# Two of eight batch pairs projected from shifted copies of x, the bias inside each batch's projection, new instruction lists

## What was changed

Pair 0 and pairs 3 to 7 keep the convolution. Their convolved x goes, batch by batch, into a tile whose other 64 partitions hold 1/64; the weight `mix` has the centred linear weight in one half and the centred bias rows (64 times the bias, plus the embedding) in the other, so one product per tile gives projection and bias. The third tap is done in two halves of 64 partitions for that.

Pairs 1 and 2 have no convolution: x is loaded three times, shifted by one column (`xa` low and high half, `xb`), and multiplied by weights scaled by the taps (`w01`, `w2b`), two products per tile. The bias product, its bf16 rounding on GpSimd and the block-diagonal weight go. The attention weights Wq and Wk are centred on VectorE ahead of one product, in place of three products in turn. EPS is added to the square sum of batches 0 to 5 through the bias of the square. The lists of all engines are in a new order.

The core of the diff (declarations, the later parts of the lists and the changed waits of other helpers are left out):

```diff
+    x_batches = x.rearrange("(k h) c t -> k c h t", h=2)
...
-                src = (bank_x[0], bank_nt)[b]
+                src = (bank_x[0], bank_s[0])[b]
                 return src[0:H, a * D:(a + 1) * D]
+            if k == 2:
+                return bank_at[0:H, n * D:(n + 1) * D]
...
+        xa = sb("xa", [128, 4, T + 1])
+        xb = sb("xb", [128, 4, T + 1])
...
             sp.dma_start(x_all[:, 0, 1:T + 1], x_pairs[0]).then_inc(landed_x[0], 16)
-            sp.dma_start(x_all[:, 1, 1:T + 1], x_pairs[1]).then_inc(landed_x[1], 16)
+            sp.dma_start(xa[0:C, 0:2, 1:T + 1], x_batches[1]).then_inc(landed_a[1], 16)
+            sp.dma_start(xb[0:C, 0:2, 0:T], x_batches[1]).then_inc(landed_b[1], 16)
+            sp.wait_ge(line_zeroed, 1)
+            sp.dma_start(line[0:1, :], rows).then_inc(landed_rows, 16)
             sp.dma_start(w_sb[:, 0:3 * D], weights[:, 0:3 * D]).then_inc(landed_w, 16)
-            for k in range(2, 5):
+            sp.dma_start(xa[0:C, 2:4, 1:T + 1], x_batches[2]).then_inc(landed_a[2], 16)
+            sp.dma_start(xa[C:, 2:4, 0:T], x_batches[2]).then_inc(landed_a[2], 16)
+            sp.dma_start(xb[0:C, 2:4, 0:T], x_batches[2]).then_inc(landed_b[2], 16)
+            for k in range(3, 5):
                 sp.dma_start(x_all[:, k, 1:T + 1], x_pairs[k]).then_inc(landed_x[k], 16)
...
-            def split_hi():
-                pool.wait_ge(cb_out, 1)
-                pool.tensor_copy(cb_rows[:, :], cb_sb[:, :]).then_inc(cb_hi_ready, 1)
-            def split_rest():
-                pool.wait_ge(cb_hi_ready, 1)
-                pool.tensor_tensor(cb_rest[:, :], cb_sb[0:64, :], cb_rows[0:64, :], ALU.subtract).then_inc(cb_rest_ready, 1)
-            def split_mid():
-                pool.wait_ge(cb_rest_ready, 1)
-                pool.tensor_copy(cb_rows[0:64, :], cb_rest[:, :]).then_inc(cb_mid_ready, 1)
-            def split_low():
-                pool.wait_ge(cb_mid_ready, 1)
-                pool.tensor_tensor(cb_rows[0:32, :], cb_rest[0:32, :], cb_rows[0:32, :], ALU.subtract)\
-                    .then_inc(cb_ready, 1)
+            def fill_shares(odd, lo, hi):
+                pool.memset(xc[odd][:, lo:hi, :], 1.0 / C).then_inc(shares_filled, 1)
...
-            def project_bias(k):
-                dst = x_bank(k)[0:H, :].rearrange("p (a d) -> p a d", d=D)
-                before = (0, 0, 1, 0, 4, 6, 10, 12)[k]
-                if before:
+            def late_and_on_time(b):
+                k = b // 2
+                if b == 2:
+                    pe.wait_ge(edges_zeroed, 2)
+                    pe.wait_ge(w01_ready, 1)
+                    pe.wait_ge(w01_late, 1)
+                pe.wait_ge(landed_a[k], 32)
+                for a in range(2):
+                    nc.tensor.matmul(x_tile(k, 2 * (b % 2) + a), xa[:, b - 2, 0:T].rearrange("c (p a) -> c a p", a=2)[:, a, :],
+                                     w01[:, :], start=(a == 0 and b % 2 == 0), stop=False)
+            def early_and_bias(b):
+                k = b // 2
+                if b == 2:
+                    pe.wait_ge(ones_ready, 1)
+                    pe.wait_ge(w2_ready, 1)
+                    pe.wait_ge(w2b_ready, 1)
+                pe.wait_ge(landed_b[k], 16)
+                for a in range(2):
+                    last = nc.tensor.matmul(x_tile(k, 2 * (b % 2) + a), xb[:, b - 2, 1:T + 1].rearrange("c (p a) -> c a p", a=2)[:, a, :],
+                                            w2b[:, :], start=False, stop=(a == 1 and b % 2 == 1))
+                last.then_inc(x_mm, 1)
+            def project(b):
+                k, odd = b // 2, b % 2
+                before = (0, 0, 0, 0, 4, 6, 10, 12)[k]
+                if before and not odd:
                     pe.wait_ge(x_scaled, before)
-                if k == 1:
-                    nc.tensor.matmul(dst, mean_w[:, 0:H], emb_c[:, :].unsqueeze(1).broadcast_to((128, 4, D)),
-                                     start=True, stop=True)
-                else:
-                    pe.wait_ge(shares_ready, 2)
-                    pe.wait_ge(cb_ready, 1)
-                    if k >= 4:
-                        pe.wait_ge(conv_ready, k + 1)
-                    nc.tensor.matmul(dst, shares_b[:, :], cb_rows[:, :].unsqueeze(1).broadcast_to((128, 4, D)),
-                                     start=True, stop=True)
-            def project_half(k, a):
-                pe.wait_ge(conv_ready, k + 1)
-                dst = x_bank(k)[0:H, 2 * a * D:2 * (a + 1) * D]
-                last = nc.tensor.matmul(dst, xc[:, k, :].rearrange("c (p a) -> c a p", a=2)[:, a, :], lin_blk[:, :],
-                                        start=False, stop=True, skip_group_check=True)
-                if a:
-                    last.then_inc(x_mm, 1)
-            def spread_constants():
-                pe.wait_ge(ones_row_ready, 1)
+                if k == 0:
+                    pe.wait_ge(shares_first, odd + 1)
+                if b == 0:
+                    pe.wait_ge(even_lin, 1)
+                    pe.wait_ge(even_rows, 1)
+                if b == 1:
+                    pe.wait_ge(odd_lin, 1)
+                    pe.wait_ge(odd_rows, 1)
+                pe.wait_ge(conv_ready, b + 1 if k == 0 else b - 3 if k == 3 else 2 * k - 2)
+                for a in range(2):
+                    last = nc.tensor.matmul(x_tile(k, 2 * odd + a), xc[odd][:, k, :].rearrange("c (p a) -> c a p", a=2)[:, a, :],
+                                            mix[:, odd, :], start=True, stop=True)
+                last.then_inc(x_mm, 1)
+            def spread_line():
                 pe.wait_ge(landed_rows, 16)
-                nc.tensor.matmul(bank_at[0:H, 0:3 * D], ones_row[:, :], rows_raw[:, :], start=True, stop=True).then_inc(rows_mm, 1)
-            def bias_row():
-                nc.tensor.matmul(bank_s[0][:, 0:D], mean_w[:, :], emb_c[:, :], start=True, stop=True)\
-                    .then_inc(cb_mm, 1)
+                pe.wait_ge(neg_ones_ready, 1)
+                nc.tensor.matmul(bank_nt[0:H, 0:3 * D], neg_ones[:, :], line[:, :], start=True, stop=True).then_inc(line_mm, 1)
             def qk_product():
-                pe.wait_ge(landed_w, 16)
-                nc.tensor.matmul(bank_s[1][:, 0:D], wq_t, wk_t, start=True, stop=True).then_inc(qk_mm, 1)
-            def qk_centre(n):
-                pe.wait_ge(cen_ready, 1)
-                pe.wait_ge(qk_step, n + 1)
-                nc.tensor.matmul(bank_s[1][:, (n + 1) * D:(n + 2) * D], (qk_raw, qk_half)[n][:, :], cen[:, :],
-                                 start=True, stop=True).then_inc(qk_mm, 1)
+                pe.wait_ge(qk_centred, 1)
+                nc.tensor.matmul(bank_s[1][:, 0:D], qk_c[:, 0, :], qk_c[:, 1, :], start=True, stop=True).then_inc(qk_mm, 1)
...
             pe.wait_ge(warm_ready, 2)
-            keep_warm(6)
-            spread_constants()
-            project_first(0)
-            bias_row()
-            project_first(1)
+            keep_warm(8)
+            project(0)
+            spread_line()
+            late_and_on_time(2)
+            project(1)
+            late_and_on_time(3)
+            early_and_bias(2)
+            early_and_bias(3)
             qk_product()
-            project_bias(1)
-            project_half(1, 0)
-            qk_centre(0)
-            project_half(1, 1)
+            late_and_on_time(4)
             wv_centre()
-            project_bias(3)
-            qk_centre(1)
-            project_bias(2)
-            project_half(2, 0)
-            project_half(2, 1)
+            early_and_bias(4)
+            late_and_on_time(5)
+            early_and_bias(5)
             turn_n1(0)
-            project_half(3, 0)
+            project(6)
+            fill()
+            fill()
             queries(0)
-            project_half(3, 1)
+            values(0)
+            project(7)
             turn_n1(1)
-            values(0)
             scores(0)
             queries(1)
             values(1)
-            project_bias(4)
-            project_half(4, 0)
...
+            def lin_mean():
+                act.wait_ge(landed_tok, 16)
+                nc.scalar.activation(junk[:, :], lin, ACT.Copy, scale=-1.0 / D, accum_out=neg_mean[:, :]).then_inc(mean_ready, 1)
+            def centre_lin():
+                act.wait_ge(mean_ready, 1)
+                nc.scalar.activation(mix[0:C, 0, :], lin[0:C, :], ACT.Identity, bias=neg_mean[0:C, :]).then_inc(even_lin, 1)
+            def mean_high():
+                act.wait_ge(high_rows, 1)
+                nc.scalar.activation(junk[C:, :], bias_rows[C:, :], ACT.Copy, scale=-1.0 / D, accum_out=rows_mean[C:, :])\
+                    .then_inc(high_mean, 1)
+            def centre_high():
+                act.wait_ge(high_mean, 1)
+                nc.scalar.activation(mix[C:, 0, :], bias_rows[C:, :], ACT.Identity, bias=rows_mean[C:, :]).then_inc(even_rows, 1)
+            def late_tap():
+                act.wait_ge(even_lin, 1)
```

(239 more changed lines are left out.)

391 lines of the change are left out of this document (179 added, 212 removed).

## The program it belongs to

```python
x_sp = depthwise_conv(x, conv_w, kernel 3, padding 1) + conv_b      # per channel, along time
x_mixed = einsum('btc,dc->btd', x_sp.T, lin_w) + lin_b + emb.mean(axis=0)
h = layernorm(x_mixed) * ln_g + ln_b
n = layernorm(h)                     # attention
QK = (n Wq)(n Wk)^T ; c0 = argmin(rowsum(QK[0]))
A = softmax(QK / 8) with row c0 set to 0 ; h = h + A (n Wv)
f = gelu(layernorm(h) tril(W1)^T + b1)
h = h + f tril(W2)^T + b2            # output 16 x 250 x 128
```

## Baseline

| | before |
|---|---|
| timed runs, us | 94.65, 98.89, 98.14 (median 98.14) |
| profiled execution, us | 94.91 |
| its span, us | 93.2 |
| TensorE busy in the span | 86.9 us (93%) |
| VectorE busy | 73.5 us (79%) |
| ScalarE busy | 70.7 us (76%) |
| GpSimd busy | 47.6 us (51%) |
| granted TensorE clock, mean | 1.0 of full speed |
| largest share of the chain of waits | TensorE 81% |

### Its profile

The page is one execution under the profiler, slowest core; times in us unless marked ns, Lnnn a source line. Parts: engine busy times, 40 slices in busy tenths (PEclk is TensorE's granted clock), DMA queues, the critical chain, the costliest instruction groups (busy, mean ns, idle before and its releaser), DMA issues.

```text
span 93.2 us, 2018 instructions
## 1 busy us (share of the span) xinstructions
PE 86.9 (93%) x568; PEld 74.3 (80%) x568; DVE 73.5 (79%) x291; ACT 70.7 (76%) x220; POOL 47.6 (51%) x70
## 2 busy tenths in 40 slices
PE   4999789999999999999999999999999999999920
PEld 1356667898999999999999999989996978877820
DVE  4338899996999799599998899699995595887530
ACT  2798699998999999799888938898649965526500
POOL 7108988657564454639529984542009204229200
PEclk9999999999999999999999999999999999999999
DMA  1891000000000000000000000000000003067353
GB/s 16 227 329 67 0 0 0 7 0 0 7 0 0 0 0 4 7 0 0 4 0 0 4 0 7 0 0 0 0 0 0 7 0 110 25 194 217 100 155 88
DMA packets 3845, 3.67 MB, mean 39 GB/s; under 512 B 425, under 2 KB 3834, under 8 KB 3834
## 3 DMA queue, kind: packets, MB, share of 16 engines
q1 hardware_dynamic: 3482, 3.23, 12.3%
q10 hardware_dynamic: 352, 0.30, 1.1%
HBM read 1.49 MB, written 2.05 MB: 38 GB/s over the span
## 4 chain that ended last, share of the span: by engine, by line
PE 81%; DVE 4%; POOL 3%; ACT 3%; DMA 3%; issue 1%; DVEq 0%; POOLq 0%
PE bank_o L520 15%; PE bank_s L495 15%; PE bank_at L507 8%; PE bank_pv L471 7%; PE bank_s L556 7%; PE bank_pv L480 7%; PE bank_nt L546 4%; PE bank_x L393 4%; PE bank_x L534 4%; PE bank_nt L460 4%; PE bank_pv L546 3%; DMA tok_w<-tok_dram 3%; POOL root_head L237 2%; PE bank_o L393 1%; PE bank_x L386 1%
## 5 line engine op out<-in xcount | busy, mean ns | idle before, releaser
L520 PE MATMUL bank_o<-pv,at_sb 125*125 125x129 f32 x128 | 16.8, 273 | 0.0
L263 POOL TENSOR_TENSOR root<-mv,neg_half 125x8 f32<-125x8 f32 (+2 forms) x6 | 7.7, 1281 | 16.9 <-DVE mv L1089 16.9
L520 PEld LDWEIGHTS bank_o<-pv,at_sb 125*125 125x125 f32 x128 | 15.7, 187 | 0.6 <-issue 0.5
L495 PE MATMUL bank_s<-n1t,pv 128*125 128x250 f32 x64 | 16.1, 374 | 0.0
L813 ACT ACTIVATE a<-bank_s,neg_max 125x250 f32<-125x250 f32 x32 | 13.3, 477 | 2.3 <-DVE neg_max L1065 2.3
L821 ACT ACTIVATE at_sb<-bank_at 125x500 f32<-125x500 f32 x16 | 9.5, 595 | 3.2 <-PE bank_at L507 2.7
L495 PEld LDWEIGHTS bank_s<-n1t,pv 128*125 128x125 f32 x64 | 10.8, 187 | 0.8
L287 POOL TENSOR_TENSOR h_all<-h_all,rows_sb 125x512 f32<-125x512 f32 x6 | 7.7, 1275 | 6.7 <-DVE h_all L1036 6.7
L293 POOL TENSOR_TENSOR hb_all<-h_all,rows_sb 125x512 f32<-125x512 f32 (+1 forms) x9 | 10.4, 1174 | 1.0 <-DVE h_all L1076 1.0
L256 POOL TENSOR_TENSOR root_all<-mv_all,neg_half 125x8 f32<-125x8 f32 (+1 forms) x6 | 9.3, 1542 | 3.3 <-DVE mv_all L1060 3.2
L1065 DVE TENSOR_REDUCE neg_max<-bank_s 125x2 f32<-125x500 f32 x16 | 10.7, 666 | 0.1
(11 more groups left out here) (142 smaller groups left out, 186.8 us busy)
## 6 DMA issues: line engine op xcount, KB each, us to landing
out_dram<-hb_all SPq DMA_DIRECT2D x7, 224.0 KB
x_all<-x_dram SPq DMA_DIRECT2D x8, 125.0 KB, 3.2
w_sb<-weights_dram SPq DMA_DIRECT2D x1, 192.0 KB, 3.9
out_dram<-hb_all SPq DMA_DIRECT2D x6, 26.0 KB
tok_w<-tok_dram ACTq DMA_DIRECT2D x1, 130.0 KB, 2.9
w_sb<-weights_dram SPq DMA_DIRECT2D x1, 128.5 KB, 3.4
out_dram<-hb_all ACTq DMA_DIRECT2D x1, 112.0 KB
out_dram<-hb_all SPq DMA_DIRECT2D x1, 112.0 KB
```

Of the source, the lines that this page charges most:

```text
L495: last = nc.tensor.matmul(s_ps[b % 2][:, a, :], p_sb(b)[:, a * H:(a + 1) * H], n1t[b % 2][:, :], start=True, stop=True)
L520: last = nc.tensor.matmul(o_ps[:, a, 0:DV], at_sb[:, c, a * H:(a + 1) * H], v_sb(b, c), start=(c == 0), stop=(c == 1))
```

## Expected

TensorE was taken as the bound from about 15 us; 0.9 + 0.2 - 0.2 = 0.9 us off the span of 93.2 gave 92.3, and 94.0 us with 1.7 us of execution beyond the span. Range 92.2 to 97.6 us.

## Measured

Change in run time: +1.6%.

| | before | after |
|---|---|---|
| median of the timed runs, us | 98.52 (94.65 to 99.36, 4 runs) | 96.14 (95.97 to 96.36, 4 runs) |
| profiled execution, us | 94.91 | 96.13 |
| its span, us | 93.2 | 94.4 |
| TensorE busy, us | 86.9 | 86.2 |
| VectorE busy, us | 73.5 | 78.9 |

Most executions of the kernel before lie near 98 to 99 us, a slower state which the kernel after did not show, so the comparison goes by its fast ones, here the single run of 94.65 us (ten more, taken with the experiments, lie between 94.51 and 95.25 us): the ratio is 1.0161, 95% interval 1.0143 to 1.0179, slower by 1.5 us. The spans of the two profiled executions differ by 1.2 us, and that is what the traces can explain.

The account below looks back on a forecast made before the run.

Parts of the forecast that it names:

- The first scores move by nothing to 0.3 us earlier.: Head: the first scores, at 15.53 us before, were to start between 0 and 0.3 us earlier.
- The ten small operations: Head, VectorE: about ten small operations come in for the centred weights and bias rows, first scaling at about 8.6 us.
- The five passes over x: Head, VectorE: five passes over x were to disappear, such as one of 0.51 us.
- The root needs no addition ahead of it: Head: the root was to start without an addition ahead of it; no separate size was given.
- Four bias products, 0.9 us, off the bound stretch.: Stretch bound by TensorE: bias products of pairs 4 to 7 go, 0.25 to 0.22 us each, 0.9 us gained.
- The extra third taps fit, at 0.2 us.: Bound stretch: four added third taps, 1.8 us on VectorE, fit into its idle time; 0.2 us taken back for tighter order.
- Weights land late and VectorE waits for them: Slower way: late weights stall VectorE 2 us, extra taps make TensorE wait another 2 us, giving 97.5 us; slower had chance 0.15.

## Afterwards

### Why the prediction was wrong

Forecast was 94.0 us, 0.9 us faster, because four bias products leave a stretch in which TensorE is always busy. Measured was 96.14 us, 1.6% slower than before (ratio 1.0161, interval 1.0143 to 1.0179). The time lies in the range of 92.2 to 97.6 us, the direction is wrong. That the range holds is luck: its upper end was set for the spread of the timed runs and for a cause that did not come about.

**Main cause.** From the first scores on, the forecast took TensorE as never waiting, and the new order of the lists stood in it at nothing. By the starts of TensorE's products, the first scores came 0.53 us later, its idle time rose by 1.08 us between 16 and 25 us and by 0.42 us in the tail, against 0.85 us less work. The largest single cause that a run shows is in the tail. The new lists put seven additions of b2 on GpSimd at the very end. The first begins 0.06 us before VectorE's last normalization, which then takes 1.49 us where one of equal size takes 0.39; the finish behind it (the last addition to the output of a pair) is late, and TensorE stands for 0.73 us. With one wait added that keeps the additions behind the normalization, the kernel took 95.28 us: 0.86 of about 1.5 us. The kernel before had this collision too, 1.48 us at 84.1 us, but VectorE's list had five of the nine finishes ahead of it, and TensorE was idle for only 0.12 us from 80 to 86 us; the new list has one ahead. So the loss seems to need both, the collision and the new order of the finishes; no run put the finishes back ahead, so the second half is argued and not shown. The prediction never looked at the tail, and of its steps this is the one whose failure a run shows most clearly.

**"The first scores move by nothing to 0.3 us earlier."** They moved 0.53 us later. VectorE's list was laid out to reach the first scaling at 8.6 us; it came at 9.29. The ten small operations were counted about right (3.1 us by their rows). What was missing: the first tap of pair 0 took 1.02 us in place of 0.41, as GpSimd's large fill ran beside it. With the fills moved behind the tap it took 0.41 us, and the first scores and everything up to the tail came 0.36 us earlier. The five passes over x that were to vanish from VectorE are four by the traces, and the split third taps of pairs 0, 3, 4 and 5 bring four back before 25 us: 13 passes stand ahead of 25 us in either kernel, so the small operations are all net load. With the tail mended, the fills moved, two DMA issues taken off ScalarE's queue and the centring of Wq and Wk left out, the kernel took 94.97 us, the level before (1.0018, interval 0.9993 to 1.0043).

**"The root needs no addition ahead of it", taken as a gain.** The addition of EPS on GpSimd went, but EPS now enters as a bias of ScalarE's square, and that had no price in the sum. The twelve squares of batches 0 to 5 take 0.37 us each, where those without the bias take 0.28 in the same trace and before, about 1.0 us more on ScalarE between 7 and 15 us, all ahead of or beside the first scores. ScalarE is busy for 9.70 of the 10 us from 10 to 20 us (9.41 before), and TensorE's two longest waits there, 0.33 us at 17.2 and 0.30 us at 19.2 us, end when a copy by ScalarE is done. No run takes the bias away, so its share of the loss is not shown.

**"Four bias products, 0.9 us, off the bound stretch."** The products did go: the sum of all products' own time fell by 1.07 us, and by 0.85 us from the first scores on. The step from there to the time failed. For pairs 4 and 5 they stood between 17 and 22 us, where TensorE was no longer the bound: its idle time from 16 to 25 us rose from 0.31 to 1.39 us, and stayed between 1.19 and 1.44 us in every run tried. This is the largest single rise in idle time, and which chain sets it is open; ScalarE's list with its longer squares is a candidate, and exchanging two copies on ScalarE moved the waits and left the sum at 1.40 us.

**"The extra third taps fit, at 0.2 us."** Right in kind and nearly in size: with the four of them cut to two columns the kernel took 95.84 us, 0.30 us less, 0.20 us of it in TensorE's idle time from 16 to 25 us. From 25 to 80 us TensorE's idle time is the same as before, 1.54 against 1.55 us.

**"Weights land late and VectorE waits for them", the way to the slower side.** That did not happen: x came three times for two pairs, and the DMA share from 5 to 10 us was 0.89 where it had been 0.50, but the sum over the attention weights started at 8.43 us with no idle time in front of it. Slower it was, by another mechanism.

On the mechanism of both collisions the Trainium skill has the page "SBUF — State Buffer", section "Who interferes with whom": a VectorE operation that uses both of its port pairs, or has two inputs in SBUF while GpSimd reads SBUF, shares a port pair with GpSimd as an exclusive lock, and whoever comes second is blocked for the whole instruction. The traces agree in the main: the blocked first tap ended 0.34 us after the fill (4.88 against 4.54), the blocked normalization 0.28 us after the addition (82.23 against 81.95), a little less than their own lengths of 0.41 and 0.39 us. They agree also in what is spared, as passes with two SBUF inputs kept 0.48 us beside a fill, which only writes. The centring of 0.56 us fits less well, as it ended only 0.07 us after its fill (6.16 against 6.09), and that the one-input operations used both port pairs is not visible in any run. In a sum made before the run, that rule would have asked for a term of about 1 us wherever such an operation on the path gets a new neighbour.

### What to carry to other kernels

When instruction lists are rearranged, look at what the two neighbours VectorE and GpSimd run at the same time, above all next to the operation on which TensorE waits last: here an addition that began 0.06 us ahead cost 1.1 us of VectorE and 0.86 us of the kernel, and a wait that seems to cost time gained it back. Moving a low-priority operation into a neighbour's idle gap can be worse than leaving it at the end (1.5 us slower here). And work taken from the bounding engine counts only where that engine is the bound in the new kernel; a head that leans on other engines has to be summed by their lists, every small operation at its 0.3 us.

### What was not expected of the hardware

- A one-input first tap on VectorE (0.41 us) took 1.02 us beside a GpSimd fill of 128 x 1000 floats, and the 64 x 128 centring 0.56 in place of 0.29 us; two-input passes beside the same fill kept 0.48 us.
- A normalization of 125 x 512 floats took 1.77 us in place of 0.69 beside an addition on GpSimd that had begun 0.06 us earlier, and one of 125 x 256 took 1.49 in place of 0.39: both took 1.1 us longer beside an operation of 1.27 us, whatever the size of VectorE's. One that began 0.65 us after an addition took 1.16 in place of 0.68 us.
- A square of 125 x 128 floats on ScalarE took 0.37 us with a bias read from a tile and 0.28 us without, in the same trace.
- Four DMA issues at the head of ScalarE's queue put its table load at 3.16 us; with two of them on SyncE's queue it came at 1.81 us.
